# Local-attention layers: the next layer's projection weights are split by ScalarE and POOL in place of VectorE

### What is the reference?

```python
for i in range(6):                      # x: 16 batches x 256 tokens x 128
    x = attn_layer(shift_tokens(x), Wqkv[i], q_scale[i], k_scale[i], Wo[i]) + x
    x = ffn_layer(shift_tokens(x), ln_g[i], ln_b[i], W1[i], b1[i], W2[i], b2[i]) + x

def attn_layer(x, Wqkv, qs, ksc, Wo):   # Wqkv: 128 x 3072, 16 heads of 64
    q, k, v = split(x @ Wqkv, 3)
    q, k = l2norm(q) * qs, l2norm(k) * ksc        # then rotary, with scales
    return local_attention(q, k, v) @ Wo          # windows of 32 tokens
```

### What does the change do?

ScalarE rounds each piece (`weights_high`) and POOL subtracts (`weights_low`); VectorE's `divide` is gone. The pieces are taken in the same turns as before; their places in the lists of ScalarE and POOL are new. The semaphore that counted both parts is two now, and TensorE and the DMA queue wait on that of the low part. At the start, ScalarE rounds the three pieces ahead of zeroing `k_t_by_head`, and POOL subtracts ahead of zeroing `v_by_window`. Two semaphores of the start (`kd_zero`, `seeded`) become one.

```diff
--- before.py
+++ after.py
@@ -114,13 +114,13 @@
         W1B = (PJ[1][:, 0:512], PJ[1][:, 512:1024], X[:])
 
         const_in, wo_in, w_in = (sem(x) for x in ("const_in", "wo_in", "w_in"))
-        v2_zero, kd_zero = sem("v2_zero"), sem("kd_zero")
-        setup, split, cs_built = sem("setup"), sem("qkv_split"), sem("cs_built")
+        v2_zero, prepared = sem("v2_zero"), sem("prepared")
+        setup, w_hi, w_lo, cs_built = sem("setup"), sem("qkv_w_hi_done"), sem("qkv_w_lo_done"), sem("cs_built")
         x_hi, x_lo, proj_qk, proj_v, squared = (sem(x) for x in ("x_hi", "x_lo", "proj_qk", "proj_v", "squared"))
         rot, sumsq, added = sem("rot"), sem("sumsq"), sem("added")
         arg_qk, arg_ln, chain, rn = sem("arg_qk"), sem("arg_ln"), sem("rs_chain"), sem("rnorm_done")
         scaled, tq_mm, tk_mm, qt_out, kt_out, halo = (sem(x) for x in ("qk_scaled", "tq_mm", "tk_mm", "qt_out", "kt_out", "halo"))
-        seeded, masked = sem("seeded"), sem("masked")
+        masked = sem("masked")
         scores, nmax, shifted, exped, esum, rsum = (sem(x) for x in ("scores", "nmax", "shifted", "exped", "esum", "rsum"))
         pt_mm, pt_out, pv_mm, o_norm, ot_mm, ot_out = (sem(x) for x in ("pt_mm", "pt_out", "pv_mm", "o_norm", "ot_mm", "ot_out"))
         v_out, v2_in = sem("v_out"), sem("v2_in")
@@ -156,7 +156,7 @@
             sp.dma_start(IDENT[:], consts["ident"]).then_inc(const_in, 16)
             sp.dma_start(W[:, O_WO:O_W1], layer_w[0, :, O_WO:O_W1]).then_inc(wo_in, 16)
             sp.dma_start(W[:, O_W1:LW], layer_w[0, :, O_W1:LW]).then_inc(w_in, 16)
-            sp.wait_ge(split, 6)
+            sp.wait_ge(w_lo, 3)
             sp.wait_ge(cs_built, 1)
             sp.dma_start(RAW[:], layer_qk[1]).then_inc(raw_in, 16)
             sp.wait_ge(v2_zero, 1)
@@ -204,8 +204,8 @@
                     tile1(m)
                     halo_copy(m)
                 if j == B and more(layer):
-                    divided, tabled, projected = held(layer * 6 + 12), held(layer + 2), held(layer * B + B)
-                    sp.wait_ge(split, divided)
+                    divided, tabled, projected = held(layer * 3 + 6), held(layer + 2), held(layer * B + B)
+                    sp.wait_ge(w_lo, divided)
                     sp.wait_ge(cs_built, tabled)
                     sp.dma_start(RAW[:], layer_qk[layer + 2]).then_inc(raw_in, 16)
                     sp.wait_ge(wo_mm, projected)
@@ -421,7 +421,7 @@
                     last.then_inc(w2_mm, 1)
 
             def first():
-                pe.wait_ge(split, 2)
+                pe.wait_ge(w_lo, 1)
                 q0(Batch(0, 0))
 
             def turn(layer, j):
@@ -434,9 +434,9 @@
                 q_t(gt[0])
                 shift(gs[0])
                 if j == -1:
-                    pe.wait_ge(split, 4)
+                    pe.wait_ge(w_lo, 2)
                 if j == B - 1 and more(layer):
-                    pe.wait_ge(split, layer * 6 + 10)
+                    pe.wait_ge(w_lo, layer * 3 + 5)
                 k0(n1)
                 out_t(ga[0])
                 k_t(gt[0])
@@ -469,9 +469,9 @@
                 mix(h)
                 probs_t(gs[2])
                 if j == -1:
-                    pe.wait_ge(split, 6)
+                    pe.wait_ge(w_lo, 3)
                 if j == B - 1 and more(layer):
-                    pe.wait_ge(split, layer * 6 + 12)
+                    pe.wait_ge(w_lo, layer * 3 + 6)
                 v0(n1)
 
                 score(gs[3])
@@ -486,21 +486,28 @@
                 out_t(ga[3])
                 k_t(gt[3])
                 if j == B - 2 and more(layer):
-                    pe.wait_ge(split, layer * 6 + 8)
+                    pe.wait_ge(w_lo, layer * 3 + 4)
                 q0(n2)
                 probs_t(gs[3])
                 wo_second(w)
             pe.wait_ge(const_in, 48)
             pe.wait_ge(setup, NSETUP)
-            pe.wait_ge(kd_zero, 1)
+            pe.wait_ge(prepared, 1)
             mm(S[:].rearrange("p (c k) -> p c k", k=P), IDR[:], IDR[:].unsqueeze(1).broadcast_to([P, 4, P]), start=True, stop=True,
-               skip_group_check=True).then_inc(seeded, 1)
+               skip_group_check=True).then_inc(prepared, 1)
             turns(pe, first, turn)
 
 
         @block.scalar
         def _(act):
             a = nc.scalar.activation
+
+            def weights_high(layer, x, sem, used):
+
+                o = slice(x * INNER, (x + 1) * INNER)
+                act.wait_ge(raw_in, layer * 16 + 16)
+                after(act, sem, used)
+                a(HI[:, o], RAW[:, o], ACT.Copy).then_inc(w_hi, 1)
 
             def high_part(m):
 
@@ -543,7 +550,7 @@
 
                 if g.live:
                     if isinstance(g.n, int) and g.n == 0:
-                        act.wait_ge(seeded, 1)
+                        act.wait_ge(prepared, 2)
                     after(act, exped, g.n)
                     a(S[:].rearrange("p (c k) -> p c k", k=P), MASK[:, g.t:g.t + 1, :].broadcast_to([P, 4, P]), ACT.Copy).then_inc(masked, 1)
 
@@ -602,11 +609,13 @@
             def first():
                 act.sem_inc(resid2, B)
                 high_part(Batch(0, 0))
+                for x in range(3):
+                    weights_high(0, x, proj_v, 0)
                 act.wait_ge(setup, 2)
-                a(KD[:].rearrange("p h c k -> p (h c) k"), ZS[:, 0:1].unsqueeze(2).broadcast_to((P, 16, KW)), ACT.Copy).then_inc(kd_zero, 1)
+                a(KD[:].rearrange("p h c k -> p (h c) k"), ZS[:, 0:1].unsqueeze(2).broadcast_to((P, 16, KW)), ACT.Copy).then_inc(prepared, 1)
                 act.wait_ge(setup, NSETUP)
                 act.wait_ge(const_in, 48)
-                act.wait_ge(kd_zero, 1)
+                act.wait_ge(prepared, 1)
                 square(Batch(0, 0), 0)
 
             def turn(layer, j):
@@ -623,6 +632,8 @@
                 square(n1, 1)
 
                 values_out(now, 1)
+                if j == B - 1 and more(layer):
+                    weights_high(layer + 1, 2, proj_v, layer * B * 2 + 2 * B)
                 q_t_out(gt[1])
                 exps(gs[1])
                 if j == 3:
@@ -635,6 +646,8 @@
                 mask_in(gt[1])
                 probs_t_out(gs[1])
                 square(n1, 2)
+                if j == B - 2 and more(layer):
+                    weights_high(layer + 1, 0, proj_qk, layer * B * 4 + 4 * B - 1)
 
                 gate(h, 0)
                 gate(h, 1)
@@ -645,6 +658,8 @@
                 k_t_out(gt[2])
                 mask_in(gt[2])
                 square(n1, 3)
+                if j == B - 2 and more(layer):
+                    weights_high(layer + 1, 1, proj_qk, layer * B * 4 + 4 * B)
                 probs_t_out(gs[2])
 
                 values_out(n1, 0)
@@ -673,6 +688,12 @@
                 tt(XLO[m.p][64:P, 1:N], XF[64:P, m.b, 0:N - 1], XHI[m.p][64:P, 1:N].bitcast(F32), ALU.subtract).then_inc(x_lo, 1)
                 pool.wait_ge(x_lo, m.n * 2 + 2)
 
+            def weights_low(layer, x):
+
+                o = slice(x * INNER, (x + 1) * INNER)
+                pool.wait_ge(w_hi, layer * 3 + x + 1)
+                tt(LO[:, o], RAW[:, o], HI[:, o].bitcast(F32), ALU.subtract).then_inc(w_lo, 1)
+
             def add_terms(m, i):
 
                 if m.live:
@@ -693,6 +714,8 @@
 
             def first():
                 low_part(Batch(0, 0), (setup, 0))
+                for x in range(3):
+                    weights_low(0, x)
                 nc.gpsimd.memset(V2[:], 0.0).then_inc(v2_zero, 1)
 
             def turn(layer, j):
@@ -700,11 +723,17 @@
                 scale(now, 0)
                 add_terms(n1, 0)
                 scale(now, 1)
+                if j == B - 1 and more(layer):
+                    weights_low(layer + 1, 2)
                 add_terms(n1, 1)
                 scale(now, 2)
+                if j == B - 2 and more(layer):
+                    weights_low(layer + 1, 0)
                 add_terms(n1, 2)
                 low_part(n2, (added, n1.n * 4 + 3))
                 scale(now, 3)
+                if j == B - 2 and more(layer):
+                    weights_low(layer + 1, 1)
                 add_terms(n1, 3)
             turns(pool, first, turn)
 
@@ -720,15 +749,6 @@
             for i in range(2):
                 cp(XHI[i][64:P, 0:1], ZS[64:P, 0:1]).then_inc(setup, 1)
                 cp(XLO[i][64:P, 0:1], ZS[64:P, 0:1]).then_inc(setup, 1)
-
-            def divide(layer, x, sem, used):
-
-                o = slice(x * INNER, (x + 1) * INNER)
-                dve.wait_ge(raw_in, layer * 16 + 16)
-                after(dve, sem, used)
-                cp(HI[:, o], RAW[:, o]).then_inc(split, 1)
-                dve.wait_ge(split, layer * 6 + 2 * x + 1)
-                tt(LO[:, o], RAW[:, o], HI[:, o].bitcast(F32), ALU.subtract).then_inc(split, 1)
 
             def tables(layer):
 
@@ -897,11 +917,6 @@
                 sum_squares(n1, 1)
                 row_sum(gs[1])
                 variance_arg(e)
```

(9 more changed lines are left out.)

### Where does the old version spend its time?

How to read it: one execution, slowest core, us unless ns; L and a number is a source line. 1 busy time by engine, 2 the same in 40 slices (tenths; PEclk the granted TensorE clock), 3 DMA queues, 4 the chain that set the end, 5 groups by cost and what they waited for, 6 DMA issues and landing times. The chain is left out here.

```text
span 4434.3 us, 116364 instructions
## 1 busy us (share of the span) xinstructions
PE 4165.1 (94%) x43493; PEld 3282.5 (74%) x43493; DVE 3726.7 (84%) x6488; ACT 3248.1 (73%) x5137; POOL 1784.9 (40%) x965
## 2 busy tenths in 40 slices
PE   6888589999999999999999999999999999979999
PEld 2444268887888878888788887888878888747776
DVE  7888788888888888888888888888888888667776
ACT  5888567777777777777777777777777777646666
POOL 0000165554555555555555555555545555200000
PEclk9999899999999999999999999999999999989999
DMA  2111133332332323323233232332323332211110
GB/s 84 44 44 41 38 70 69 67 71 61 89 71 66 71 62 88 72 64 71 62 88 73 63 71 62 88 74 64 69 62 94 68 70 63 56 62 46 48 43 29
DMA packets 351688, 287.85 MB, mean 65 GB/s; under 512 B 231920, under 2 KB 236400, under 8 KB 350000
## 3 DMA queue, kind: packets, MB, share of 16 engines
q1 hardware_dynamic: 351152, 280.60, 26.1%
HBM read 45.45 MB, written 4.33 MB: 11 GB/s over the span
## 5 line engine op out<-in xcount | busy, mean ns | idle before, releaser
L681 POOL TENSOR_TENSOR qk_rotated<-qk_rotated,rotary_sines 128x1024 f32<-128x1024 f32 x384 | 924.8, 2408 | 1496.0 <-DVE rotary_sines L763 1496.0
L692 POOL TENSOR_TENSOR qk_rotated<-qk_rotated,rnorm 128x1024 f32<-128x1024 f32 x384 | 733.8, 1911 | 7.4
L771 DVE TENSOR_REDUCE qk_sumsq<-qk_squared 128x16 f32<-128x1024 f32 x384 | 465.1, 1211 | 92.0 <-ACT qk_squared L518 92.0
L232 PE MATMUL ps_proj<-qkv_w_hi,x_shifted_hi 128*128 128x512 f32 x1152 | 512.2, 445 | 18.4 <-DVE rotary_sines L763 11.6
L525 ACT ACTIVATE q_t<-ps_qk_t 128x512 f32<-128x512 f32 x384 | 229.7, 598 | 406.8 <-PE ps_qk_t L288 398.1
L753 DVE TENSOR_TENSOR qk_rotated<-ps_proj,rotary_scaled 128x1024 f32<-128x1024 f32 x384 | 466.9, 1216 | 4.5 <-ACT qk_squared L518 4.2
L763 DVE TENSOR_TENSOR rotary_sines<-ps_proj,rotary_scaled 128x1024 f32<-128x1024 f32 x384 | 466.0, 1213 | 1.4 <-POOL qk_rotated L681 1.4
L234 PE MATMUL ps_proj<-qkv_w_hi,x_shifted_lo 128*128 128x512 f32 x1152 | 459.7, 399 | 0.0
L539 ACT ACTIVATE k_t_by_head<-ps_qk_t 64x512 f32<-64x512 f32 x768 | 451.0, 587 | 10.5 <-PE ps_qk_t L297 1.1
L233 PE MATMUL ps_proj<-qkv_w_lo,x_shifted_hi 128*128 128x512 f32 x1152 | 455.8, 396 | 0.0
L313 PE MATMUL ps_scores<-k_t_by_head,q_t 128*32 128x128 f32 x12288 | 415.1, 276 | 10.0 <-issue 4.8
(11 more groups left out here) (304 smaller groups left out, 9687.8 us busy)
## 6 DMA issues: line engine op xcount, KB each, us to landing
v_by_window<-v_tokens SPq DMA_DIRECT2D x1152, 128.0 KB, 2.4
v_by_window<-v_tokens SPq DMA_DIRECT2D x384, 64.0 KB, 2.0
k_t_by_head<-k_t_by_head SPq DMA_DIRECT2D x96, 256.0 KB, 4.3
e_w_in<-combine_saved SPq DMA_DIRECT2D x64, 256.0 KB, 3.1
v_by_window<-v_by_window SPq DMA_DIRECT2D x192, 64.0 KB, 2.0
qkv_w_raw<-in_layer_qk_dram SPq DMA_DIRECT2D x7, 1664.0 KB, 8.8
f_k_stacked<-f_k_hi SPq DMA_DIRECT2D x64, 64.0 KB, 2.0
f_k_stacked<-f_k_lo SPq DMA_DIRECT2D x64, 64.0 KB, 2.0
```

The source lines that it names most:

```text
L232: mm(out, hi, HI[:, o:o + 512], start=True, stop=False)
L681: tt(u, u, TB[:], ALU.add).then_inc(added, 1)
L692: tt(u, u, r.unsqueeze(3).broadcast_to((P, 2, 8, DH)), ALU.mult).then_inc(scaled, 1)
L771: nc.vector.reduce_sum(SS[:, 16 * i:16 * i + 16], SQ[:].rearrange("p (h e) -> p h e", e=DH), AX).then_inc(sumsq, 1)
```

### What were the times without the change?

| what | value |
|---|---|
| measured time, median of 3 | 4436.79 us |
| span of the profiled execution | 4434.3 us |
| TensorE busy, whole span | 4165.1 us (94%) |
| VectorE, ScalarE, POOL busy | 3726.7 (84%), 3248.1 (73%), 1784.9 us (40%) |
| TensorE busy from 2750 to 3300 us | 538.56 of 550 us, granted clock 0.99 |
| VectorE, ScalarE, POOL busy there | 482.68, 417.72, 294.82 us |
| weight cast on VectorE (L729), 18 times | 693 / 1624 / 6523 ns (least, median, most) |
| weight subtraction on VectorE (L731), 18 times | 1224 / 1226 / 2805 ns |
| ScalarE square of 128x1024 (L518) | 1023 ns |
| POOL sum of two 128x1024 (L681) | 2408 ns |

### What was expected?

TensorE sets the pace in the six layers (538 of 550 us). Five boundaries gaining 8.0 us each give 40 us, the start 2 more: 4437 - 42 = 4395; predicted 4396 us, range 4386 to 4412.

### What happened to the run time?

The kernel needs nearly the same time, 0.49% less.

The kernel after takes 4414.84 us (median of 4 runs, 4413.75 to 4416.04) against 4436.85 us before in the same comparison: a ratio of 0.9951, 95% interval 0.9939 to 0.9963, so 22 us faster. The forecast was 4396 us with a range of 4386 to 4412; the direction holds, the gain is about half of what was forecast.

The account below looks back on a forecast made before the run.

Parts of the forecast that it names:

- the start: Before the layers: the seed matmul's wait until 534.73 for ident_r ends earlier, perhaps 2 us more won.
- the price of the old boundary: At each of five layer boundaries: VectorE's divisions make TensorE lose about 10.4 us, 8.8 in the boundary turn.
- what stays at a boundary: At each boundary after the change: 2.4 us of loss remain, so a boundary gains 8.0 us.
- POOL's passes lie in gaps where they delay nothing.: At the boundaries: POOL's passes of about 2.4 us fit in gaps of 5 to 7 us, costing nothing.
- The product for the new layer's rotary table takes 0.68 us, of which TensorE feels 0.4.: At the boundary: the 0.68 us table product stays on VectorE and costs 0.4 us.
- the fall of TensorE's clock behind the long wait: Behind the old 4.90 us shift wait: lower clock for about 4 us; no cost left for it after the change.
- the pass ahead of the gates: ScalarE's pass ahead of its q_t copy, before the gates, costs about 1.0 us a boundary.
- the pass ahead of the probabilities' copy: ScalarE's pass before probs_t_out leaves about 0.5 us of cost a boundary.
- the one behind the values: ScalarE's pass behind the values costs about 0.5 us a boundary.
- the rival: ScalarE's passes delay masks, scores, products and drop the clock, 11 us a boundary: about 4440 us; chance of slower 0.02.

### Why the gain was half of what was forecast

The forecast was 4396 us, 41 us less than before; 4414.84 us were measured, 22 less. It had each of the five boundaries between layers fall from 10.4 us of loss to 2.4, and the start give 2 us more.

**The cause of the 22 us.** The splits of the next layer's weights (three pieces, q, k and v) no longer stand on VectorE ahead of a row maximum that TensorE's next matmul, the shift, waits for. Put back on VectorE at the five boundaries, the k piece costs 10.2 us (4425.05 against 4414.84 us), the q piece 5.8 us more (4430.83), and the rest, the v piece and the start, is 5.6 us (4436.40 before). That this is where the gain lies was right, and so was the price of the old boundary: the boundary turn of 42.5 us and the next of 35.3 are 10.4 us over two ordinary ones.

**The cause of the missing half.** The step that failed is what stays at a boundary: the forecast gave it 2.4 us (0.4 for the table product, 2.0 for ScalarE's passes, nothing for POOL's and nothing for the clock); the trace after shows 5.9 (39.65 and 33.77 us on average, less twice 33.74). Five times the difference is 17.5 of the 19 us that are missing. At the two operations below VectorE stood still until POOL's instruction was done, and POOL's scaling in turn took 2.35 us in place of 1.90 where the table product had got in ahead of it; the forecast priced VectorE's work and POOL's as if they ran side by side. Two terms fell to this:

- *POOL's passes lie in gaps where they delay nothing.* They delay no work of POOL, which has the gaps. But the k subtraction (2.36 us) follows straight on POOL's scaling, and VectorE's first operation behind it, a maximum of 64 columns, took 2.37 us where an ordinary turn has about 1.2. With this subtraction left out it took 0.22, the shift matmul waited 0.70 us in place of 2.84, the clock stayed up, and the kernel took 4402.25 us, 12.6 less.
- *The product for the new layer's rotary table takes 0.68 us, of which TensorE feels 0.4.* It took 0.68 only because the divisions had pushed it behind POOL's sum and scaling. With VectorE free earlier it meets POOL's sum and takes 2.00 us. With all splitting work left out of the boundaries the product alone made the shift wait 1.66 us, and the kernel took 4394.19 us. With the product moved behind the next row maximum, and everything else kept, the kernel took 4403.19 us. The two parts overlap: both lie in one 2.84 us wait, and either cure also ends the lower clock, so their gains don't add up.

Taken out one after the other, they account for the whole. The boundary turn took 38.53 us in the kernel after where the clock stayed up, 36.37 without POOL's subtraction of the k piece, 35.79 without any splitting work (again where the clock stayed up), and an ordinary turn takes 33.74. So of the 5.9 us about 2.2 are the k subtraction, 0.6 the rest of the splitting work (ScalarE's passes and POOL's subtraction of the q piece), 2.1 the table product, and 1.1, the mean over five boundaries, the lower clock.

The Trainium skill has the rule, on the page "SBUF — State Buffer", section "Who interferes with whom": VectorE and GpSimd (POOL) share a pair of SBUF ports by an exclusive lock, taken by a VectorE instruction with two SBUF inputs when the GpSimd one reads SBUF, or by one in a two-port mode, and whoever comes second is blocked until the other's instruction is finished. The trace agrees: the table product (two SBUF inputs) took 2.00 us in place of 0.68 and ended 0.55 us behind POOL's sum.

**The clock.** The forecast took the fall of TensorE's clock behind the long wait as gone. A wait of 2.84 us was still followed by 3.4 us at a granted clock of 0.51 (1.2 GHz) at four of five boundaries, 1.4 us each. Waits of 0.7 us had none behind them; with no splitting work, waits of 1.7 us had one at two of five boundaries.

**ScalarE's passes.** The forecast put 1.0 us on the pass ahead of the gates, and TensorE waits 0.98 us there. It put 0.5 on the pass ahead of the probabilities' copy: 0.72. It put 0.5 on the one behind the values: nothing, since the turn with the v piece is an ordinary one, 33.8 us. But that a wait is in the trace doesn't make it a price: with the k piece's pass moved out of the way the 0.72 went, and the time stayed (4413.99 us), because VectorE was held by POOL a little later all the same. And with no splitting work at all both waits went, 1.7 us together, but the shift waited 1.67 us in place of the 0.70 that it waited with only POOL's k subtraction left out, and the turn was 0.6 us shorter. So the rival, that ScalarE's passes ate the gain, accounts for at most 0.6 us a boundary.

**The start.** The forecast put about 2 us on it. The seed matmul came at 530.99 in place of 534.73, and the first mean matmul 2.0 us earlier (628.21 against 630.21). Of both, 0.35 us come from the phases ahead: ScalarE's first rounding of the layers began at 522.66 in place of 523.01. From there to the first mean matmul it is 105.55 us in place of 107.20, and 105.55 to 105.61 in all seven traces with the new start. So the start is worth 1.65 us: right in size.

**What stays open.** With q and k back on VectorE the boundary turns took 214.0 us in their sum against 212.7 before. The traces show two differences: 0.11 us more between two small operations of VectorE ahead of the division, which makes the shift wait 5.03 us in place of 4.91, and the lower clock, which at three boundaries ended 1.3 to 1.9 us later in the turn, so that more of it fell on matmuls behind the wait. No run tells where either comes from. Nor was the kernel run with both cures at once, the table product moved and the k subtraction elsewhere, so how near it would come to 4396 us is not shown.

### What carries over to other kernels?

Work that moves from VectorE to POOL can take VectorE with it: ask of every VectorE operation near the new place whether it has two SBUF inputs, or is a cast or a scalar operation from SBUF, and add what is left of POOL's instruction to it; here the products with one input in PSUM (1.21 to 1.23 us), and the reductions (1.17 to 1.22 us for 128x1024), kept their time. A duration read in the old trace holds only for the moment at which the operation ran: when the work ahead of it goes, it may meet a neighbour that it used to miss, as the table product did (0.68 to 2.00 us). Moving work is worth its old wait less what the next neighbour in line makes TensorE wait; leaving the work out altogether (4394.19 us here) gives the floor of all its places in one run.

### What did the runs show of the hardware that was not expected?

- A VectorE operation that waits for POOL got in between two POOL instructions that stand back to back, but only that one. With ScalarE's pass for the k piece moved later, the 64-column maximum ended at 3248.31, 0.08 us behind POOL's scaling, and the next operation, 66 columns of int32 from SBUF, took 2.27 us in place of 0.20 and ended at 3250.62, 0.06 us behind POOL's subtraction. So small operations of 0.2 us can be held for the whole of a POOL instruction. The division of the kernel before shows the same order: the cast got in between POOL's sum and scaling, and the subtraction behind it was held until the scaling was done.
- What POOL does decides what it holds. At the start of the kernel before, a subtraction with two SBUF inputs was done after 1.54 us, beside the first microsecond of POOL's 6.9 us memset, which only writes, and the cast behind it was held for 6.52 us, to 0.55 us behind the memset's end.
- ScalarE is not touched: its 18 passes over 128x1024 took 1040 to 1070 ns, POOL busy or not. The page "SBUF — State Buffer" of the Trainium skill says in "Who interferes with whom" that the scalar engine never waits for another. The trace agrees, with those 1040 to 1070 ns.
- Operations of VectorE with one input in PSUM kept their time beside POOL: 1.21 to 1.23 us for the rotary products in every run.
